# VectorE's program of an edge pass: a loop over bodies of four slots, or all 57 slots written out

## What was changed

VectorE's program of each edge pass is no longer produced by `slots_of_pass` but by `unrolled_pass`, which calls the same slot function 57 times with known numbers. The loop, its counter and the addresses and semaphore values formed from it go; in their place stand constants. The order of the work and its waits in a slot stay as they are. The block numbers are still read into registers from `block_of`. SyncE, ScalarE and TensorE keep their loops.

```diff
@@ -146,6 +146,12 @@
             fn(Slot(ring, ring + j, i))
     for first in range(ring + rounds * period, GROUPS + 2):
         fn(Slot(ring, first))
+
+
+def unrolled_pass(fn, ring):
+
+    for g in range(GROUPS + 2):
+        fn(Slot(ring, g))
 
 
 NODE_RING = 4
@@ -1439,7 +1445,7 @@
                 if not c.within(-1):
                     add(w, last_unit, blocks[last_unit])
 
-            slots_of_pass(slot, dve, ring)
+            unrolled_pass(slot, ring)
 
         @blk.tensor
         def _(pe):
```

## The computation

```python
def gat_conv(x, W, attn_l, attn_r, src, dst, n_nodes):      # the common core of the six layers
    feat = (x @ W).reshape(n_nodes, H, D)
    e = leaky_relu(einsum(feat, attn_l)[src] + einsum(feat, attn_r)[dst], NEG_SLOPE)
    m = segment_max(e, dst)
    ex = exp(e - m[dst])
    denom = segment_sum(ex, dst)
    return segment_sum((ex / denom[dst])[:, :, None] * feat[src], dst)
...
h = maximum(_layernorm(x), 0.0); x = x + layer0(h)           # 8 heads x 32
h = maximum(_layernorm(x), 0.0); x = x + layer1(h)           # two gat_conv: 8 x 64, then 1 x 256
h = maximum(_layernorm(x), 0.0); x = x + layer2(h, edge_attr) # 1 x 256, edge term of 64 attributes
h = maximum(_layernorm(x), 0.0); x = x + layer3(h)           # two gat_conv with self loops: 4 x 128, 1 x 256
```

## Baseline

| what | value |
|---|---|
| time, median of 3 (lowest to highest) | 4249.95 us (4248.28 to 4252.83) |
| the profiled execution: own time, span | 4253.13 us, 4250.9 us |
| PE busy | 3483.9 us (82%), mean granted clock 0.794 |
| VectorE (DVE) busy | 2859.7 us (67%), 9821 instructions |
| GpSimd (POOL) busy | 2623.4 us (62%), of it 2508.9 us in 2640 gathers of 950 ns |
| GpSimd's idle time before gathers put down to its own issue | 728.2 us in 2277 times |
| ScalarE (ACT) busy | 2540.2 us (60%) |
| instruction queues q14 and q8 | 1.25 MB and 0.54 MB, 0.1% of the DMA engines each |

### Profiler output for the unedited kernel

The page is one execution under the profiler, slowest core; times in us unless marked ns, Lnnn a source line. Parts: engine busy times, 40 slices in busy tenths (PEclk is TensorE's granted clock), DMA queues, the critical chain, the costliest instruction groups (busy, mean ns, idle before and its releaser), DMA issues. The chain is left out here.

```text
span 4250.9 us, 78975 instructions
## 1 busy us (share of the span) xinstructions
PE 3483.9 (82%) x15162; PEld 2516.4 (59%) x15163; DVE 2859.7 (67%) x9821; ACT 2540.2 (60%) x7614; POOL 2623.4 (62%) x2900
## 2 busy tenths in 40 slices
PE   3887778669999978888876899875999996698994
PEld 3555555347777765666654666643777774466663
DVE  5877778768888865565654555566778788454545
ACT  2666666359999965555534555533888872455552
POOL 4666665357777617777727777724777750677772
PEclk7666666779999986676796766778999999777776
DMA  6444444367777625544454444446777764344444
GB/s 179 127 131 130 130 123 115 108 194 218 218 219 219 195 68 143 144 143 141 142 168 127 120 119 120 119 137 203 219 220 221 220 182 89 109 120 119 120 120 132
DMA packets 330324, 645.08 MB, mean 152 GB/s; under 512 B 70905, under 2 KB 192218, under 8 KB 330138
## 3 DMA queue, kind: packets, MB, share of 16 engines
q0 software_dynamic: 155168, 467.51, 39.3%
q1 hardware_dynamic: 174250, 175.18, 13.8%
q10 hardware_dynamic: 720, 0.59, 0.0%
HBM read 585.23 MB, written 57.78 MB: 151 GB/s over the span
## 5 line engine op out<-in xcount | busy, mean ns | idle before, releaser
L1226 POOL DMA_INDIRECT e_rows<-dram_rows_table,src_of x2640 | 2508.9, 950 | 1240.8 <-issue 728.2
L1496 PE MATMUL e_ps_sum<-e_rows,e_onehot 128*128 128x260 f32 (+3 forms) x7040 | 2314.4, 472 | 44.1 <-DVE acc L1377 34.8
L1496 PEld LDWEIGHTS e_ps_sum<-e_rows,e_onehot 128*128 128x128 f32 x7040 | 1494.5, 230 | 336.1 <-issue 66.4
L1577 ACT ACTIVATE e_rows<-e_rows 128x64 f32<-128x64 f32 (+3 forms) x5500 | 1611.2, 377 | 0.1
L1545 ACT ACTIVATE e_onehot_T<-onehot_nodes 128x1024 bf16 (+1 forms) x330 | 347.9, 1054 | 1124.0 <-PE e_ps_logits L1466 1071.8
L1377 DVE TENSOR_TENSOR acc<-acc,e_ps_sum 128x520 f32 (+3 forms) x1320 | 672.2, 509 | 281.3 <-PE e_ps_sum L1496 135.5
L1295 DVE TENSOR_TENSOR_SCAN e_ps_logits<-e_pens,e_ps_logits 8x128 f32<-8x128 bf16 (+2 forms) x330 | 137.3, 416 | 412.6 <-PE e_ps_logits L1456 386.9
L1587 ACT ACTIVATE e_onehot<-e_bytes_in 128x1024 f32<-128x1024 uint8 x330 | 345.7, 1047 | 53.7 <-PE e_ps_sum L1496 53.4
L1357 DVE TENSOR_TENSOR e_rows<-e_rows,e_ps_weights 128x512 f32<-128x512 f32 (+1 forms) x660 | 343.3, 556 | 0.0
L692 PE MATMUL n_ps_proj<-a_wx,n_hT 128*128 128x258 f32 (+1 forms) x1000 | 278.8, 422 | 0.0
L1517 PEld LDWEIGHTS e_ps_chain<-e_links,spread 1*128 1x128 f32 (+2 forms) x660 | 109.9, 207 | 283.9 <-DVE e_links L1311 266.6
(11 more groups left out here) (179 smaller groups left out, 3331.6 us busy)
## 6 DMA issues: line engine op xcount, KB each, us to landing
e_rows<-dram_rows_table,src_of POOLq DMA_INDIRECT x2640
e_bytes_in<-dram_onehot SPq DMA_DIRECT2D x275, 128.0 KB
e_pens<-dram_pen SPq DMA_DIRECT2D x1265, 8.0 KB
e_dst_bcast<-dram_dst_local SPq DMA_DIRECT2D x55, 256.0 KB
e_ea_in<-in_edge_attr SPq DMA_DIRECT2D x55, 256.0 KB, 2.7
dram_rows_table<-n_tb SPq DMA_DIRECT2D x75, 128.5 KB, 2.6
dram_x_mid<-n_x_out SPq DMA_DIRECT2D x75, 128.0 KB, 2.2
a_node_in<-dram_x_mid SPq DMA_DIRECT2D x75, 128.0 KB, 2.5
```

The lines of the kernel that those rows point to most:

```text
L1226: nc.gpsimd.indirect_dma_start(out=rows[r][:, s, 0:L.row], out_offset=None, in_=io[f"rows{n}"][:, :], in_offset=bass.IndirectOffsetOnAxis( ...
L1496: mm = nc.tensor.matmul(ps_sum[k % sum_bufs][:, 512 * h:512 * h + HALF], onehot[:, q, s, :], rows[r][:, s, HALF * h:HALF * (h + 1)], start ...
L1577: m = nc.scalar.activation(R[:, s, h * D:(h + 1) * D], R[:, s, h * D:(h + 1) * D], ACT.Copy, scale=R[:, s, F + h:F + h + 1])
```

## On the chip

Change in run time: -1.4%.

| | before | after |
|---|---|---|
| time, median (lowest to highest of 4 runs) | 4251.39 us (4248.28 to 4253.97) | 4191.41 us (4182.78 to 4196.50) |
| ratio after to before, 95% interval | | 0.9857 (0.9838 to 0.9876) |
| the profiled execution: time, span | 4253.13 us, 4250.9 us | 4182.78 us, 4180.8 us |
| granted clock | 0.794 | 0.803 |

The kernel is faster by 1.4%, about 60 us (0.0143 x 4251; 53 to 69 by the interval). The profiled execution of after is the fastest of its four, 70.1 us shorter in span, so its stages add up to a little more than the medians' difference.

What follows compares the result with a forecast made beforehand. VectorE was taken to bound pass 0, TensorE passes 1 and 4, GpSimd passes 2, 3 and 5. The sum was 4250 - 70 (pass 0's edges) - 3 (constants elsewhere) = 4177 us, range 4158 to 4215.

Steps and rivals of the forecast that it cites:

- The reading of the stall: Pass 0, VectorE's taken back edges: instructions are fetched anew after the jump; an edge costs 6 to 7 us.
- the idle time with no releaser: Pass 0, taken back edges: VectorE stands still 2.0 to 2.7 us, 11 times, 25.0 us in all.
- the second stop: Pass 0, slot behind the back edge: VectorE stands again for 2.30 us, taken as the same refill.
- the counter-case: Straight code exposes 2.3 us stalls: pass 0 gains only 35 us, other passes lose, time 4295 us; chance of slower 0.04.
- pass 0: VectorE's 11 back edges there, at 6 to 7 us each, give 66 to 77 us; counted as 70.
- GpSimd's floor: Pass 0: eight gathers of 0.95 us busy and about 0.3 us of issue, 10 us a group, just below VectorE.
- constants in place of register values: Passes 1 to 5: constants for register values give perhaps 3 us.
- only slack: Pass 2: GpSimd bounds it, and VectorE's first instruction waits 2.44 us, so the edge shows little.

## Afterwards

### Why the prediction was right, and where it missed

**The main cause.** In pass 0 VectorE's loop body had 288 instructions, and each of the 11 taken back edges (jumps back to the start of the body) stalled it: 2.0 to 2.7 us at the edge (25.0 us in all) and 2.2 to 3.0 us more in the slot behind (27.0 us in all). Written out, the stalls are gone, and pass 0 went from 637.1 to 576.8 us, 60.3 of the 70.1 us that the profiled executions differ by (medians: 4251.39 and 4191.41 us). With pass 0 alone written out the kernel took 4196.07 us, a ratio of 0.9866 to before against 0.9857 for the whole change.

**The reading of the stall was right.** The prediction took the idle time with no releaser, and the second stop, for instructions fetched anew after the jump. It had seen the second stop put down to a sum; at six of the 11 edges it has no releaser either. Shortening that body to 232 instructions, with loop and jumps kept, removed both and took the kernel to 4183.31 us in one run; the instruction queue's bytes in pass 0 fell from 0.57 to 0.11 MB. Doubling all bodies to eight slots (382 to 569 instructions, as many in a slot as before) brought stalls of up to 5.1 us into passes that had none, and the kernel took 4286.47 us, with fewer than half the jumps. No jump back over 194 to 232 instructions stalled like this; those over 288 and over 387 to 569 did.

The Trainium skill, page "Runtime: NRT & Kernel Launch", section "Instruction fetch mechanics", says that fetching is sequential and that a taken branch to a block no longer held forces a fetch ahead of execution. The runs agree in kind, with 2.0 to 5.1 us at an edge. By an estimate from the page's size of what is held, 512 instructions in two blocks of 256, a body of 288 lies within two blocks for most placements; here it stalled at all 11 edges, and the measurement decides.

**Straight code did not stall as the counter-case said.** That case was one exposed stall of 2.3 us per body's worth of straight code and a time of 4295 us. In pass 0 after, the first instruction of a slot waited 0.2 us in all without a releaser, and the longest such wait of any VectorE instruction, at four places in the pass, was 0.55 us.

**The term that was mis-sized: pass 0.** It was counted as 66 to 77 us, 70 in the sum, from slots going back to 10.26 us, sometimes with 0.9 us more. It gave 60.3 us, with slots of 10.67 us. The step that failed is GpSimd's floor: it was put at 10.0 us a group from a gather of 0.95 us, as if that were fixed. With VectorE's stalls gone, gathers ran without a pause beside VectorE's one-hot comparisons, and more of them waited until these ended (33 of 421 gathers took over 1.2 us, against 10 of 420): from slot 8 to slot 48 the longest took 2.79 us, before 1.40, and the average over the pass was 1.035 us instead of 0.966. Eight times 1.035 + 0.30 is 10.7 us, the slot that was measured. With the comparisons cut to 8 columns (which leaves most of the one-hot matrices zero) the gathers were back at 0.946 us, a slot took 9.97 us, and pass 0 539.1 us. So the hold-up costs the changed kernel up to 38 us in this pass; that figure also holds the time that VectorE saves on the comparisons, whose plain slots were at 10.26 us. The gathers alone took 30 us longer than before (435.80 against 405.86 us).

The Trainium skill, page "SBUF — State Buffer", section "SBUF: two separate sides", says that VectorE, in a mode that uses two ports, and GpSimd share a pair of memory ports under an exclusive lock: the one that starts first has it for its whole instruction, and the other waits in full. The trace agrees with the waiting: the gather ends 0.13 or 0.82 us behind the 128x1024 comparison, and with that one cut, 0.13 or 0.83 us behind the eight short ones. It does not show the order so: the gather of 2.79 us began 0.36 us ahead of the first comparison, and it was the gather that waited. Which property of the comparisons takes the lock was not shown; reading f32 instead of bf16 changed neither their time nor the gathers'.

**The other passes.** The prediction gave passes 1 to 5 3 us together, for constants in place of register values. They gave 3.4 us together in the profiles, but the agreement is luck: pass 2 gained 9.9 us, where the prediction saw only slack, and passes 1 and 4 lost 3.4 and 3.1. Pass 2 took 542.2 us and 540.9 to 542.5 us in the other kernels with straight code there, and 548.7 to 553.7 us with bodies of four, so its gain belongs to writing out that pass. GpSimd's idle time there fell from 137.9 to 131.0 us, its longest wait from 1.1 to 0.3 us, which is 6.9 of the 9.9 us. How VectorE's loop delays a gather there stays open. The loss in passes 1 and 4 appears in every kernel with straight code there (583.9 to 584.8 and 567.2 to 567.8 us) and in none with bodies of four (581.3 to 583.2 and 564.1 to 566.0 us). It is spread over the slots, whose median length went from 10.60 to 10.65 us in pass 1 and from 10.31 to 10.36 us in pass 4, and its cause stays open.

**The time.** 4177 us was forecast with 4158 to 4215 as the range, and 4191 us lies in it. In the profiled executions pass 0 fell 9.7 us short of its 70, and 6.4 us that came from outside the passes, which no step foresaw, made up most of it: that is luck. The median of after lies 8.6 us above its profiled execution, within the spread of the runs (4182.8 to 4196.5 us).

### What to carry to other kernels

Where an engine's idle time at the first instruction of a loop body has no releaser and comes once per round, count the body's instructions, and compare with loops of the same kernel that show none; merging a few small instructions can do as much as writing the loop out (4183.31 us in one run and 4191.41 us here, where the merged instruction was also 0.42 us a slot shorter). A longer body to save jumps can be worse than the jumps. When a stall goes, ask which engine then sets the pace, and whether its instruction times, read while it was waiting for a third of the time (224 of 637 us here), still hold when it runs beside the others without a pause.

### What the runs showed of the hardware

- VectorE's back edge: no such stall with bodies of 194 to 232 instructions. With 288 it was 2.0 to 2.7 us and 2.2 to 3.0 us more behind it, with 569 in the same pass 1.9 to 2.2 and 2.2 to 2.7 us. It was 3.0 to 3.3 us with 387, 4.7 to 5.1 us with 411 and 3.7 to 4.0 us with 427.
- The instruction queue moved about 5 packets of 8.2 KB for each edge with 288 (56 packets in 11 edges). That is more than the body alone, by an estimate: pass 0 written out has 2551 VectorE instructions more than with the body of 232 and moved 20 packets more (33 against 13), about 128 instructions a packet, so 288 instructions are 2.3 packets.
- Straight code of 2326 to 3161 instructions a pass ran with only short waits without a releaser, of 0.55 us at most in pass 0; the program's fetches of the whole kernel went from 1.25 to 1.57 MB on queue 14.
- One comparison of 128x1024 with two inputs took 1.22 us, eight of 128x128 with one input 1.64 us together. The one held gathers up as well (1.021 us on average, up to 2.0 us beside it).
- A GpSimd gather of 0.95 us can take up to 2.8 us beside VectorE's comparisons. The distance between the two does not settle it: of gathers that began 0.83 us behind the first of the eight comparisons, those of before took 0.94 to 1.05 us, and those of after 0.95, 1.04 and 1.59 us.
